# Rows of the input spaced 13.25 KB apart in DRAM in place of 12 KB, in a grouped 1x1 convolution with GELU

## The diff under test

The host lays x out as [unit, channel, 3392], of which the first 3,072 columns of a row hold data and the last 320 are zero and never read. A load then reads 128 rows of 12 KB whose starts are 13,568 bytes apart; before, they were 12,288 bytes apart and the block was dense. The transposing and padding on the host is outside the time. The stores and the layout of `out` are as they were.

```diff
 HEAD = 1024
 WIDE = 3072
+PITCH = WIDE + 320
 UNITS = (COLUMNS - HEAD) // WIDE
...
-    x = nc.dram_tensor("x", [C * (COLUMNS - HEAD)], fp32, kind="ExternalInput").ap()
+    x = nc.dram_tensor("x", [UNITS, C, PITCH], fp32, kind="ExternalInput").ap()
...
     def in_dram(u):
-        block = x[C * u * WIDE:C * (u + 1) * WIDE]
-        return block.rearrange("(c n) -> c n", c=C)
+        return x[u, :, :WIDE]
...
-            in_maps.append({"x": np.concatenate([columns[:, a:b].reshape(-1) for a, b in spans[1:]]),
+            units = np.zeros((UNITS, C, PITCH), dtype=x.dtype)
+            units[:, :, :WIDE] = columns[:, HEAD:].reshape(C, UNITS, WIDE).transpose(1, 0, 2)
+            in_maps.append({"x": units,
                             "wc_head": np.concatenate([wc[group], columns[:, :HEAD]], axis=1)})
```

## The program it belongs to

```python
# x: (8, 512, 128, 128) float32; wc: (4, 128, 128) float32
xr = jnp.transpose(x, (0, 2, 3, 1)).reshape(B, H, W, 4, 128)
out = jnp.einsum('bhwij,ijk->bhwik', xr, wc)
out = out.reshape(B, H, W, C).transpose(0, 3, 1, 2)
return jax.nn.gelu(x + out, approximate=False)
```

## The kernel as it stood

| what | value |
|---|---|
| time, median of 3 runs | 204.27 us (203.56 to 204.59) |
| the profiled execution: its own time | 203.83 us |
| its span, slowest core | 202.3 us (cores 200.5 to 202.3) |
| TensorE / VectorE / ScalarE busy | 63% / 44% / 34% of the span |
| bytes moved per core | 67.24 MB, 332 GB/s over the span |
| DMA packets | 6,918 |

### Its profile

How to read it: one execution, slowest core, us unless ns; L and a number is a source line. 1 busy time by engine, 2 the same in 40 slices (tenths; PEclk the granted TensorE clock), 3 DMA queues, 4 the chain that set the end, 5 groups by cost and what they waited for, 6 DMA issues and landing times.

```text
span 202.3 us, 1196 instructions; the slowest of 8 cores (200.5 to 202.3 us)
## 1 busy us (share of the span) xinstructions
PE 128.3 (63%) x256; PEld 39.4 (19%) x256; DVE 88.5 (44%) x128; ACT 68.3 (34%) x65; POOL 0.2 (0%) x4
## 2 busy tenths in 40 slices
PE   0759999999999999999999999999100000000000
PEld 0223223232322222222222222223000000000000
DVE  0126676666666666767676767676200000000000
ACT  0040254545454646454545555595300000000000
POOL 0000000000000000000000000000000000000000
PEclk9988999999999999999999999999955555555555
DMA  5999999999999999999999999999999999999995
GB/s 142 251 318 362 330 356 327 313 335 326 317 335 343 303 279 328 355 323 362 333 345 340 384 392 348 350 357 345 355 350 357 345 349 352 347 362 343 352 369 214
DMA packets 6918, 67.24 MB, mean 332 GB/s; under 512 B 768, under 2 KB 768, under 8 KB 1792
## 3 DMA queue, kind: packets, MB, share of 16 engines
q1 hardware_dynamic: 6048, 64.03, 94.2%
q10 hardware_dynamic: 864, 3.15, 3.8%
HBM read 33.62 MB, written 33.55 MB: 332 GB/s over the span
## 4 chain that ended last, share of the span: by engine, by line
PE 62%; DMA 5%; issue 3%; ACT 1%; DVE 0%; SPq 0%; DVEq 0%; ACTq 0%
PE products L152 58%; DMA places<-x 5%; PE parked L152 4%; ACT places L176 1%; DVE places L163 0%; SPq L129 0%; DVEq L161 0%; ACTq L174 0%
## 5 line engine op out<-in xcount | busy, mean ns | idle before, releaser
L152 PE MATMUL products<-places,weights_head 128*128 128x512 f32 x240 | 117.3, 611 | 5.2
L163 DVE TENSOR_TENSOR places<-products,places 128x512 f32<-128x512 f32 x120 | 82.9, 691 | 39.6 <-PE products L152 39.6
L176 ACT ACTIVATE places<-places 128x1024 f32<-128x1024 f32 x60 | 63.3, 1057 | 65.1 <-DVE places L163 65.1
L152 PEld LDWEIGHTS products<-places,weights_head 128*128 128x128 f32 x240 | 35.7, 188 | 86.8 <-issue 86.8
L152 PE MATMUL parked<-places,weights_head 128*128 128x512 f32 x12 | 7.3, 761 | 2.5 <-DMA places<-x 2.4
L152 PE MATMUL products<-weights_head 128*128 128x512 f32 x4 | 3.7, 1080 | 6.4 <-DMA weights_head<-wc_head 6.4
L163 DVE TENSOR_TENSOR parked<-parked,places 128x512 f32<-128x512 f32 x6 | 4.2, 699 | 5.6 <-PE parked L152 5.6
L163 DVE TENSOR_TENSOR weights_head<-products,weights_head 128x512 f32<-128x512 f32 x2 | 1.4, 691 | 9.5 <-PE products L152 9.5
L176 ACT ACT_TABLE_LOAD x1 | 1.3, 1283 | 11.0 <-DVE weights_head L163 11.0
L152 PEld LDWEIGHTS parked<-places,weights_head 128*128 128x128 f32 x12 | 2.5, 230 | 8.0 <-issue 8.0
L176 ACT ACTIVATE places<-parked 128x1024 f32<-128x1024 f32 x3 | 2.8, 1015 | 0.0
## 6 DMA issues: line engine op xcount, KB each, us to landing
places<-x SPq DMA_DIRECT2D x21, 1536.0 KB, 50.1
out<-places SPq DMA_DIRECT2D x19, 1536.0 KB, 46.4
out<-places ACTq DMA_DIRECT2D x6, 512.0 KB, 22.9
weights_head<-wc_head SPq DMA_DIRECT2D x1, 576.0 KB, 5.2
out<-weights_head SPq DMA_DIRECT2D x1, 512.0 KB, 45.5
```

Of the source, the lines that this page charges most:

```text
L152: nc.tensor.matmul(product(u, n, first), weights, cells(u, first, BANK), start=True, stop=True).then_inc(product_ready, 1)
L163: nc.vector.tensor_tensor(total, product(u, n, first), cells(u, first, BANK), ADD).then_inc(sum_ready, 1)
L176: nc.scalar.activation(result(u, first, PIECE), source, GELU).then_inc(gelu_ready, 1)
```

## Timing with the edit

The kernel needs nearly the same time, 0.33% more.

The changed kernel took 204.72 us (median of 20 runs, 204.08 to 205.95), the kernel before 204.19 us (median of 20, 203.56 to 204.79). The ratio is 1.0033, with a 95% interval of 1.0019 to 1.0046: half a microsecond slower, inside the 0.5% band, where 2.2 us less had been forecast. The profiled execution took 204.91 us, and its slowest core, core 7, spans 203.4 us.

A forecast was written before the change was run, and what follows sets the result against it. The prediction took the DMA engines to bound the kernel from first to last; only the read rate of x could change, and a quarter of 8.6 us was counted: 204.3 - 2.2 = 202.1 us, range 197.5 to 206.0 us.

The forecast's parts named there:

- the sum: Whole kernel: 204.3 us less 2.2 us from faster reads of x gives 202.1 us.
- the direction: Whole kernel: the change makes it faster, by 2.2 us.
- the likeliest case: Whole kernel: faster by over 0.5%, chance 0.48; within 0.5% had 0.32, slower by over 0.5% 0.20.
- The bound: Whole kernel: DMA engines, 100% busy in both long stretches, set the time; compute, done by about 145 us, does not.
- Nothing moves but addresses: SyncE's queue: 6,048 packets, 64.03 MB and transfer order stay; only the DRAM addresses read by the 21 loads change.
- The room in the read rate: Loads of x, 33.0 MB: 101.6 us at 325 GB/s, 93.0 at 355; up to 8.6 us could return, a quarter counted.
- The other side: Loads of x: odd 256-byte starts and gaps give 314 GB/s, 3.6 us more, 207.9 us; slower by over 0.5%: 0.20.

## Looking back

### Why the prediction was wrong, point by point

Mean span below is the span averaged over the eight cores and over all executions compared. The measured 204.72 us lies inside the stated range of 197.5 to 206.0 us, and a time within 0.5% had been given a chance of 0.32; the sum, the direction and the likeliest case (faster, 0.48) were wrong.

**The bound: right.** The prediction said that the DMA engines set the time from first to last and that compute does not. With all compute left out and every transfer kept, the kernel took 0.9983 of its time (0.9961 to 1.0004).

**Nothing moves but addresses: right.** It said that packets, bytes and order stay. They did: 6,048 packets and 64.03 MB in SyncE's queue before and after.

**The room in the read rate: the step that failed.** The prediction saw 325 GB/s while x is read and 355 GB/s while out is written, took the gap of 8.6 us for something that other addresses might give back, and, having no row that told this from reads that are simply slower, counted a quarter of it, 2.2 us. None of the spacings tried gave any of it back. On one chip, dense rows, rows 13 KB, 13.25 KB and 256 KB apart were all read at 317 to 320 GB/s, the dense ones fastest. Nor were the engines' own uses of SBUF the reason: without any compute the reads ran at 329 GB/s, the stores alone at 352. The gap was also a little overstated: the stretch of 355 GB/s holds the 10 us or so in which reads and stores overlap, and with stores alone it is 352, so that 7.8 us and not 8.6 lay between the two. In every run the lower rate goes with reading and the higher with storing. Which part of the path makes reads slower, whether sharing between cores or the way into SBUF, was not tried and stays open. The likeliest case should have been no change.

**The other side: right in sign and in one of its two causes, wrong in size.** It named rows that start on odd multiples of 256 bytes, and gaps between rows, and priced them together at 3.6 us from the rate of an early stretch; the change cost 0.5 us on the slowest core and 0.65 us in the mean span. That stretch, 5 to 20 us, is slow with dense rows too (308 GB/s, against 332 in 20 to 95 us), so its rate was no price of gaps; the change lowered it to 301. Odd multiples of 256 bytes are not needed for the loss: with 256 unused columns, so that every row starts on a multiple of 1 KB, the kernel took 1.0058 of the time before (1.0030 to 1.0086). Whether they add to it in the first 20 us is open. The Trainium skill, "DMA: Bandwidth & Descriptors", section "How a descriptor splits into AXI transactions", says that a descriptor starting on a 256-byte boundary is split without extra reads; 13,568 bytes are 53 x 256, and by that rule the change adds none. The trace agrees so far as the 1 KB starts gained nothing.

**The main cause of the measured outcome: gaps between the rows of a load make the reads of x slightly slower.** Shown with compute left out: rows 13.25 KB apart against dense rows cost 1.14 us of span averaged over the cores (standard error 0.11), and the read stretch fell from 329.0 to 325.8 GB/s, which is 1.0 us for 33.0 MB; about half of it is lost before 20 us. It is not the larger tensor: with dense rows and 160 KB unused after each unit the mean span was 0.23 us under that of the kernel before, where the change on the same chip was 0.65 us above it. Of this the slowest core, which is the metric, shows 0.5 us on one chip (ratio 1.0033, 1.0019 to 1.0046) and nothing certain on another (1.0005, 0.9984 to 1.0026). There the slowest core lay 1.4 us above the mean with dense rows and 0.9 us with the change, so a smaller spread between cores hid most of the loss. Not every gap brings that: with rows 13 KB apart the slowest core lay 1.6 us above the mean, and the ratio was 1.0058. Why gaps cost anything, and why the spread shrinks with rows 13.25 KB apart, stays open.

The Trainium skill, on the same page, section "Latency and other measured facts", reports that DMA copies between HBM tensors lose rate at row pitches of large powers of two (207 GB/s at 512 KiB, 103 at 4 MiB), and that padding the 4 MiB pitch by 4 KiB restores it. No run here had so wide a pitch; at 256 KB the read rate was 316.9 GB/s against 319.9 with dense rows, so up to there nothing had collapsed that padding could restore.

### What to carry to other kernels

Two rates in one profile are not a loss and its cure: before counting on the gap between a read stretch and a write stretch, look for two stretches of the same direction that differ, and without them take no change as the likeliest case. Even such a pair is only a reason for a test: here 5 to 20 us read at 308 GB/s and 20 to 95 us at 332, and the spacings of rows tried moved the slow one by 10 GB/s at most, mostly downwards. Where rows are 12 KB long and the DMA engines are full, the spacings tried here, up to 256 KB, moved the read rate by 1% at most, and dense rows were the best of them. When an effect is half a microsecond on the slowest of eight cores, compare the mean span of all cores too: here it showed 0.65 and 1.14 us where the slowest core showed 0.0 to 0.8.

### What the runs showed of the hardware that was not expected

- Reads and writes together ran faster than either alone. In the kernel before, core 0: 344 GB/s as the reads end, 375 while the last of them overlap with stores, 352 after. A line has the window, its length, the busy us (instructions) of PE, PEld, DVE, ACT and POOL, the clock, the DMA share and GB/s.

```profile
100.00:110.00 10.00, 9.56 (x21) 2.90 (x20) 6.70 (x11) 5.29 (x5) 0.00 (x0) 1.00 1.01 344
110.00:125.00 15.00, 14.39 (x30) 4.31 (x30) 10.21 (x15) 7.48 (x8) 0.00 (x0) 1.00 1.01 375
125.00:200.00 75.00, 16.71 (x35) 5.00 (x34) 12.44 (x18) 13.00 (x13) 0.00 (x0) 0.64 1.01 352
```

- It shows without compute too: 372 GB/s in 110 to 125 us on core 6 of the dense kernel with all compute left out. Whether a kernel that keeps both directions going throughout holds such a rate was not tried. By an estimate, the excess over 352 GB/s in these 15 us is 0.35 MB, under two packets of 12 KB for each of the 16 DMA engines, so it may also belong to the turn from reads to stores. The 3.1 MB that ScalarE's queue stores among the reads, from 28 to 66 us, raised the rate little: over the eight cores of the kernel before, 40 to 65 us gave 332 GB/s and 65 to 95 us 327.
- Chips differ in the read rate and hardly in the write rate: 327 GB/s in 5 to 95 us and 353 with stores alone (130 to 190 us) on the first, 318 and 352 on the slower one, for the same changed kernel; its median was 204.7 us on the one and 207.5 us on the other.
- Rows 256 KB apart, 128 to a load, cost 0.5% of the time (1.0051, 1.0029 to 1.0072).
